# Cross-attention in fp32r parts: the second batch's query projection two key tiles earlier, and four low parts made by GpSimd

## The chip, the cores and the metric

The kernel runs on one core of a Trainium2 chip. The metric is the device time of one execution in microseconds (us), the median of several runs. Its engines are named as in the profile: PE is TensorE (PEld its weight loads), DVE is VectorE, ACT is ScalarE, POOL is GpSimd, SP is SyncE, which here only issues DMAs. SPq and POOLq stand for the DMA issues of SP and POOL.

## The reference

Eight batches; 512 queries and 1601 keys of width 256; 16 heads of width 16.

```
q_ = (x @ Wq + bq);  k_ = (ctx @ Wk + bk);  v_ = (ctx @ Wv + bv)        # split into 16 heads
scores = einsum('bqhd,bkhd->bhqk', q_, k_) / sqrt(16)
attn = softmax(scores)
out = einsum('bhqk,bkhd->bqhd', attn, v_) @ Wo + bo
return layernorm(x + out) * ln_g + ln_b
```

## The kernel before

**High and low parts.** Every operand of a projection or of the scores is split into a high part (rounded to fp32r) and a low part (the value less its high part), and a product is a sum of three matmuls (high by high, low by high, high by low). ACT makes high parts by copying, and a subtraction makes the low part. For the first batch that subtraction is DVE's: `ctx_low(j)` for the four column pieces of the context (402, 402, 400 and 400 columns in two halves, so 128x804 or 128x800 elements), `q_low(m)` for the two halves of the projected queries, `keys_low(j)` for the first head pair's keys, and one for each group of weights.

**Units and tiles.** Four heads are a group, a unit is a group of a batch (32 units), a unit has 13 key tiles of 128 keys (the last 65). The main loop walks over 32 x 13 = 416 tiles, two in a pass: four score matmuls a tile (L1141), four exponentials on ACT (L782), the probabilities times the values (L1175). The shift of the softmax, each query's largest score, must be known before a unit's scores, so PE computes them a unit ahead, on the high and low parts without the shift (L1051 and L1058), and DVE reduces them (L896 and L899). A reduction's result is turned by PE (L1063), written by DVE (L907, L933) and put by SP into rows of the queries by four small DMAs (`place_shift`, L421).

**The order.** A planner writes one list of items: maxima, turns, projections (`pq` queries, `pk` keys, `pv` values, `fk` and `gk` the first batch's first group of heads), output projections. Items before the main loop are done in list order, those in it stand in gaps between the score matmuls. A projection of the next batch goes to a fixed tile of the batch: `pk` of its first half at tiles 16, 18, 20 and 22, and so on. Items of tiles s and s+1 are handed out at the even s. `pq` stands at tiles 1 and 2 in all batches but the first, where `LATE_QUERIES` moves it. All items share four PSUM banks (the ring). PE waits for the engine that took the item before in the bank; each engine takes its items in list order.

**Around the change.** In the first batch the second batch's queries are projected (L1072), copied by ACT to `whole` (L720), split by POOL (L565, L568) and stored to `qparts` in four DMAs by POOL (L576). `whole` is then reused for the second batch's keys: ACT's first copy of them (L732) waits until the four have landed (`q_written`, L727), and ACT's later exponentials are queued behind it. `whole` was used just before for the first batch's second half of keys, whose store (`kparts`, L581) ACT awaits before the queries' copy (L719), and SP before it loads the third group's operands (L476, `load_kq(0, 2)`). SP's list after that is `load_v(0, 2)`, `place_shift(1)`, `load_kq(0, 3)`, `load_v(0, 3)`, the loads of the third batch's x and context.

**At the start** POOL clears two key buffers, waits for the context, issues three small loads (`bo_row` and two more) and has nothing to do until the first low part of L612. DVE does, in this order: `ctx_low(0)`, `ctx_low(1)`, `q_low(0)`, `keys_low(0)`, `ctx_low(2)`, `keys_low(1)`, `ctx_low(3)`, `keys_low(2)`, four maxima, `keys_low(3)`, `q_low(1)`, the low part of Wv, and then maxima among the rest. PE's `fk` j waits for `ctx_low(j)`.

Of the kernel before, what the change touches and what calls it, by code (L numbers as in the profile page):

```python
# [5 lines left out]
F32 = mybir.dt.float32  # L6
F32R = mybir.dt.float32r
BF16 = mybir.dt.bfloat16
ALU = mybir.AluOpType
# [5 lines left out]
BATCHES, QUERIES, DIM = 8, 512, 256  # L15
# [4 lines left out]
HALVES = DIM // P  # L20
# [15 lines left out]
HI, LO = 0, 1  # L36
# [6 lines left out]
KWIDE = [402, 402, 400, 400]  # L43
KFIRST = [sum(KWIDE[:j]) for j in range(4)]
KPIECES = len(KWIDE)
# [43 lines left out]
FIRST_KEYS = KPIECES - 1  # L89
# [13 lines left out]

LATE_QUERIES = 9


def of_batch(it, b):
# [92 lines left out]
def xattn_kernel(nc, xT_in, ctxT_in, columns_in, x, Wq, Wk, Wv, Wo, bo, ln_g, ln_b, out):  # L202
    plan = Plan()
# [5 lines left out]
    with ExitStack() as stack:  # L209
# [3 lines left out]
        def sem(name):  # L213
            return stack.enter_context(nc.semaphore(name))
# [4 lines left out]
        wparts = [sb(f"wparts{n}", [P, 3, HALVES, DIM], F32R) for n in (HI, LO)]  # L219
# [8 lines left out]
        ctx_in = sb("ctx_in", [P, HALVES, KP], F32)  # L228
# [66 lines left out]
        keys_ones = [sem(f"keys_ones{g}") for g in range(GROUPS)]  # L295
        weights_hi = sem("weights_hi")
        weights_lo = sem("weights_lo")
        x_loaded = sem("x_loaded")
        ctx_loaded = sem("ctx_loaded")
        first_ctx_loaded = [sem(f"first_ctx_loaded{n}") for n in range(2)]  # L300
# [65 lines left out]
        def took(n):  # L366

            return (plan.act_number if plan.items[n][0] in BY_ACT else plan.dve_number)[n] + 1
# [4 lines left out]
        def _(sp):  # L373
# [73 lines left out]
                                     (q_high0 if part == HI else q_whole0)[src, 0:QUERIES]  # L447
                                     ).then_inc(first_q_placed[p], 16)
            sp.wait_ge(first_q_high, HALVES)
            sp.wait_ge(first_q_low, HALVES)  # L450
            store_first_q()
            sp.wait_ge(first_k_low, KPIECES)
            store_first_k()
# [17 lines left out]
            load_v(0, 0)  # L471
            place_shift(0)
            load_v(0, 1)
            sp.wait_ge(first_lo, 1 + KPIECES)
            load_ctx(1)
            sp.wait_ge(k_written[1], 16 * KQ_STORES)  # L476
            sp.wait_ge(keys_ones[2], 1)
# [54 lines left out]
        def _(pool):  # L532
# [6 lines left out]
                               pattern=[[-1, P]], channel_multiplier=1).then_inc(ident_made, 1)  # L539
            for g in range(1, GROUPS - 1):  # L540
                pool.memset(keys[g][:, :, :].bitcast(F32), 1.0).then_inc(keys_ones[g], 1)
            pool.wait_ge(first_ctx_loaded[1], 16)
            for t, v in ((bo_row, bo), (g_row, ln_g), (b_row, ln_b)):
                pool.dma_start(t[:, :], v.partition_broadcast(P)).then_inc(rows_loaded, 16)

# [116 lines left out]
        def _(act):  # L662
# [107 lines left out]
                elif it[0] in BY_ACT:  # L770
                    take(n)

            act.wait_ge(weights_lo, 2)
            act.wait_ge(pair_low, 2 * KPIECES)

            def exps(s, h):
# [57 lines left out]
        def _(dve):  # L834
# [15 lines left out]
            def ctx_low(j):  # L850
                cols = slice(KFIRST[j], KFIRST[j] + KWIDE[j])
                dve.wait_ge(first_hi, 2 + j)
                dve.tensor_tensor(ctxT[LO][:, :, cols], ctx_in[:, :, cols], ctxT[HI][:, :, cols].bitcast(F32),
                                  ALU.subtract).then_inc(first_lo, 1)

            def q_low(m):
                cols = slice(m * QUERIES, (m + 1) * QUERIES)
                dve.wait_ge(act_took, took(plan.at["pq", 0, m]))
                dve.tensor_tensor(q_whole0[:, cols].bitcast(F32R), q_whole0[:, cols], q_high0[:, cols], ALU.subtract
                                  ).then_inc(first_q_low, 1)  # L860

            def keys_low(j):
                n = plan.at["fk", 0, j]
                cols = slice(KFIRST[j], KFIRST[j] + KWIDE[j])
                dve.wait_ge(item_made, n + 1)
                dve.wait_ge(first_k_made, j + 1)
                for i in range(2):
                    rows = slice(TILE * i + 2 * HD, TILE * (i + 1))
                    made = dve.scalar_tensor_tensor(  # L869
                        out=keys[0][rows, 0, cols], in0=bank_of(n)[rows, 0:KWIDE[j]], scalar=bk_rows[rows, 0:1],  # L870
                        in1=keys[0][rows, 0, cols].bitcast(F32), op0=ALU.add, op1=ALU.subtract)
                made.then_inc(dve_took, 1)
# [7 lines left out]

            ctx_low(0)
            ctx_low(1)
            q_low(0)
            keys_low(0)
            ctx_low(2)
            keys_low(1)
            ctx_low(3)
            keys_low(2)

            def take(n):  # L890
                it = plan.items[n]
                bank = bank_of(n)
                dve.wait_ge(item_made, n + 1)
                if it[0] == "Y":
                    _, u, p, t, c, i = it
                    dve.tensor_reduce(mx[u % 2][:, i, p, t, c:c + 1], bank, AX.X, ALU.max).then_inc(dve_took, 1)  # L896
                elif it[0] == "R":
                    _, u, p, i = it
                    dve.tensor_reduce(mx[u % 2][:, i, p, :, WIDE],  # L899
                                      bank[:, 0:QTILES * EVEN].rearrange("p (t k) -> p t k", t=QTILES)[:, :, 0:REST],  # L900
                                      AX.X, ALU.max).then_inc(dve_took, 1)
                elif it[0] == "m":
                    u = it[1]
                    if u >= 2:
                        b, g = divmod(u - 2, GROUPS)
                        dve.wait_ge(shift_placed[g], 16 * 4 * (b + 1))
                    dve.tensor_copy(negT[u % 2][HI][:, :], bank[0:SHIFTS, 0:P]).then_inc(neg_high, 1)  # L907
                elif it[0] == "o":
                    _, b, t = it
                    if t == 0 and b + 2 < BATCHES:  # L910

                        dve.wait_ge(ctx_split, CTX_STEPS * (b + 2))
                    o = bank.rearrange("p (h w) -> p h w", w=32)
                    dve.reciprocal(rden[:, t, :], o[:, :, HD]).then_inc(rden_ready, 1)
                    dve.wait_ge(rden_ready, QTILES * b + t + 1)
                    dve.tensor_tensor(o_norm[:, t, :, :], o[:, :, 0:HD],
                                      rden[:, t, :].unsqueeze(2).to_broadcast([P, HEADS, HD]), ALU.mult
                                      ).then_inc(dve_took, 1)
                elif it[0] == "fk":
                    keys_low(it[2])  # L920
                    q_low(1)
                    dve.wait_ge(weights_hi, 2)
                    dve.tensor_tensor(wparts[LO][:, 2, :, :], w_in[:, 2], wparts[HI][:, 2, :, :].bitcast(F32),
                                      ALU.subtract).then_inc(weights_lo, 1)
                else:
                    _, b, t = it
                    dve.wait_ge(resid_ready, QTILES * b + t + 1)
                    dve.tensor_tensor(y[:, t, :], bank[:, 0:DIM], y[:, t, :], ALU.add).then_inc(dve_took, 1)
# [99 lines left out]
        def _(pe):  # L1028
            terms = [(k, pair) for k in range(HALVES) for pair in PRODUCTS]

            def item(n):
# [42 lines left out]
                elif it[0] == "pk":  # L1074
                    _, b, m, j = it
                    if b:
                        pe.wait_ge(ctx_split, CTX_STEPS * b)
                    else:
                        pe.wait_ge(first_lo, 1 + KPIECES)
                    cols = slice(KFIRST[j], KFIRST[j] + KWIDE[j])  # L1080
                    for k_mm, (k, (pw, px)) in enumerate(terms):
                        mm = pe.matmul(bank[:, 0:KWIDE[j]], wparts[pw][:, 1, k, m * P:(m + 1) * P],  # L1082
# [1 line left out]
                elif it[0] in ("fk", "gk"):  # L1084
# [1 line left out]
                    p = 0 if it[0] == "fk" else 1  # L1086
                    pe.wait_ge(rows_hi, HALVES)
                    pe.wait_ge(rows_lo, HALVES)
                    pe.wait_ge(first_lo, 2 + j)
                    cols = slice(KFIRST[j], KFIRST[j] + KWIDE[j])  # L1090
                    for k_mm, (k, (pw, px)) in enumerate(terms):
                        mm = pe.matmul(bank[:, 0:KWIDE[j]], wk_rows[pw][:, k, p, :], ctxT[px][:, k, cols],
# [1 line left out]
                elif it[0] == "pv":  # L1094
                    _, b, j = it
                    if b == 0 and j == 0:
                        pe.wait_ge(weights_lo, 2)
                    for kt in range(VTILES * j, min(VTILES * (j + 1), KTILES)):
                        w = P if kt < FULL else REST
                        i = kt - VTILES * j  # L1100
# [182 lines left out]
```

## Time and profile before

| | us |
|---|---|
| median of 3 runs | 1315.29 |
| the three runs | 1312.72, 1315.29, 1320.73 |
| the profiled execution, by the same clock | 1314.95 |
| its span from first to last instruction | 1313.1 |

Times within the span count from its first instruction. 1.85 us of the execution lie outside the span. In a timeline a row is start, duration, engine, line, operation, output and inputs, how many instructions it merges, and in brackets the idle time ahead of it with what ended it. The granted clock is 1.00 where TensorE runs at 2.4 GHz and 0.50 where it runs at 1.2 GHz.

### The profile page before, as it was taken

To read this page: it belongs to the slowest core of one execution; us is meant where nothing else is said; L and a number is where in the kernel's file an instruction comes from. 1 tells how busy PE (TensorE), PEld (TensorE's weight loads), DVE (VectorE), ACT (ScalarE), POOL (GpSimd) and SP (SyncE) were. 2 spreads that over 40 slices of the span, in tenths; PEclk is the share of its full clock that TensorE was granted. 3 is DMA by queue.
4 is the path that set the end of the run, shared out by engine and by line. 5 is a ranking of instruction groups with operands and counts; after the bars stand their busy time and mean duration, and the time that the engine had idled before them with its cause. 6 is when DMAs were issued, how large, how long until landed. Compare 5 with 4: busy or idle time off the path is not lost.

```text
span 1313.1 us, 22788 instructions
## 1 busy us (share of the span) xinstructions
PE 1270.1 (97%) x8604; PEld 599.3 (46%) x8604; DVE 1096.0 (83%) x1976; ACT 983.4 (75%) x1894; POOL 414.6 (32%) x345
## 2 busy tenths in 40 slices
PE   7998899999999999999999999999999999999997
PEld 6643454445444444444544445444444445434323
DVE  7787688898888988898788988889888988899942
ACT  4356678778787778777787787877778778787875
POOL 3662202724054330725018140453307251011201
PEclk8989899999999999999999999999999999999989
DMA  4667082923737356552828337372464517362000
GB/s 147 167 188 189 13 147 98 175 97 77 155 93 146 99 100 149 99 115 83 150 98 154 110 79 140 103 158 86 102 161 85 113 33 141 107 134 35 31 2 17
DMA packets 49334, 143.67 MB, mean 109 GB/s; under 512 B 13604, under 2 KB 16164, under 8 KB 49220
## 3 DMA queue, kind: packets, MB, share of 16 engines
q1 hardware_dynamic: 34248, 101.94, 34.6%
q0 software_dynamic: 14832, 40.27, 12.0%
q8 instruction: 68, 1.11, 0.4%
q14 instruction: 42, 0.34, 0.1%
q10 hardware_dynamic: 144, 0.00, 0.0%
HBM read 87.84 MB, written 53.35 MB: 108 GB/s over the span
## 4 chain that ended last, share of the span: by engine, by line
PE 82%; DVE 9%; ACT 3%; DMA 3%; issue 2%; POOL 1%; SPq 0%; DVEq 0%; ACTq 0%; POOLq 0%
PE psum L1175 27%; PE psum L1141 25%; PE psum L1051 8%; DVE mx L896 6%; PE psum L1102 6%; PE psum L1082 6%; PE psum L1058 2%; PE psum L1072 2%; ACT probs L782 1%; ACT probs L791 1%; PE psum L1122 1%; PE psum L1109 1%; DMA qparts<-whole 1%; DMA kparts<-whole 1%; DMA qrys<-qparts 1%
## 5 line engine op out<-in xcount | busy, mean ns | idle before, releaser
L896 DVE TENSOR_REDUCE mx<-psum 128x1 f32<-128x512 f32 x1536 | 973.4, 683 | 142.1 <-PE psum L1051 141.4
L782 ACT ACTIVATE probs<-psum 128x512 f32<-128x512 f32 x1600 | 843.0, 599 | 211.5 <-PE psum L1141 211.0
L1141 PE MATMUL psum<-qrys,keys 50*128 50x512 f32 x1600 | 556.1, 440 | 13.1 <-ACT probs L782 13.0
L1051 PE MATMUL psum<-keys,qrys 48*128 48x512 f32 x1536 | 539.8, 442 | 5.9 <-DVE keys L869 1.4
L1141 PEld LDWEIGHTS psum<-qrys,keys 50*128 50x128 f32 x1600 | 256.9, 183 | 434.9 <-ACT probs L782 393.1
L1175 PE MATMUL psum<-probs,vals 128*17 128x512 f32 (+1 forms) x3328 | 443.4, 605 | 3.0 <-ACT probs L791 1.2
L1051 PEld LDWEIGHTS psum<-keys,qrys 48*128 48x128 f32 x1536 | 244.0, 186 | 26.7 <-DVE mx L896 9.0
L565 POOL TENSOR_TENSOR high<-whole,zero 128x1604 fp32r<-128x1604 f32 (+1 forms) x22 | 56.2, 2552 | 504.2 <-ACT whole L732 468.0
L1175 PEld LDWEIGHTS psum<-probs,vals 128*17 128x17 f32 (+1 forms) x3328 | 55.3, 95 | 136.1 <-issue 110.7
L594 POOL TENSOR_TENSOR rstd<-mv,eps 128x1 f32<-128x1 f32 x32 | 6.6, 205 | 294.7 <-DVE mv L951 219.3
L1102 PE MATMUL psum<-wparts,ctxT 128*128 128x256 f32 (+1 forms) x624 | 88.4, 289 | 3.7 <-DVE negT L933 3.7
L1082 PE MATMUL psum<-ctxT,wparts 128*128 128x402 f32 (+1 forms) x384 | 90.0, 371 | 0.4 <-DVE mx L896 0.2
L1102 PEld LDWEIGHTS psum<-wparts,ctxT 128*128 128x128 f32 (+1 forms) x624 | 76.5, 184 | 20.4 <-DVE mx L896 11.7
L1082 PEld LDWEIGHTS psum<-ctxT,wparts 128*128 128x128 f32 x384 | 68.1, 194 | 23.6 <-DVE mx L896 14.3
L568 POOL TENSOR_TENSOR whole<-whole,high 128x1604 fp32r<-128x1604 f32 (+1 forms) x22 | 71.1, 3230 | 1.7
L899 DVE TENSOR_REDUCE mx<-psum 128x4 f32<-128x260 f32 x128 | 51.4, 423 | 22.0 <-PE psum L1058 20.5
L744 ACT ACTIVATE v_stage<-psum 128x256 f32<-128x256 f32 (+1 forms) x104 | 34.7, 382 | 42.1 <-PE psum L1102 42.1
L1058 PE MATMUL psum<-keys,qrys 48*128 48x66 f32 x512 | 63.9, 267 | 0.4
L1058 PEld LDWEIGHTS psum<-keys,qrys 48*128 48x128 f32 x512 | 60.1, 189 | 5.7 <-DVE mx L896 3.8
L732 ACT ACTIVATE whole<-psum,columns 128x402 f32<-128x402 f32 (+1 forms) x60 | 35.8, 596 | 27.8 <-PE psum L1082 20.2
L561 POOL TENSOR_TENSOR ctxT<-ctx_in,ctxT 128x3208 fp32r<-128x3208 f32 x7 | 49.6, 7080 | 0.5
L557 POOL TENSOR_TENSOR ctxT<-ctx_in,zero 128x3208 fp32r<-128x3208 f32 x7 | 38.7, 5531 | 0.0
(101 smaller groups left out, 609.8 us busy)
## 6 DMA issues: line engine op xcount, KB each, us to landing
keys<-kparts SPq DMA_DIRECT2D x62, 401.0 KB, 8.7
vunits<-v_stage SPq DMA_DIRECT2D x8, 1768.0 KB, 6.1
vals<-vunits SPq DMA_DIRECT2D x32, 442.0 KB, 4.8
keys<-kparts SPq DMA_DIRECT2D x62, 200.5 KB, 7.1
kparts<-high POOLq DMA_DIRECT2D x15, 802.0 KB, 8.1
kparts<-whole POOLq DMA_DIRECT2D x15, 802.0 KB, 10.1
ctx_in<-in_ctxT SPq DMA_DIRECT2D x7, 1604.0 KB, 6.7
qrys<-qparts SPq DMA_DIRECT2D x62, 128.0 KB, 8.8
```

What stands on the lines that cost most here:

```text
L561: pool.tensor_tensor(ctxT[LO][:, :, :], ctx_in[:, :, :], ctxT[HI][:, :, :].bitcast(F32), ALU.subtract).then_inc(ctx_split, 1)
L565: pool.tensor_tensor(high[:, 0:width], whole[:, 0:width], zero[:, 0:1].to_broadcast([P, width]), ALU.add).then_inc(made_high, 1)
L568: pool.tensor_tensor(whole[:, 0:width].bitcast(F32R), whole[:, 0:width], high_f32[:, 0:width], ALU.subtract).then_inc(made, 1)
L782: act.activation(probs[0:rows, s % PBUFS, h * BANK:(h + 1) * BANK], s_bank[n % SBANKS][0:rows, :], ACT.Exp, scale=SCALE).then_inc(probs_re ...
L896: dve.tensor_reduce(mx[u % 2][:, i, p, t, c:c + 1], bank, AX.X, ALU.max).then_inc(dve_took, 1)
L899: dve.tensor_reduce(mx[u % 2][:, i, p, :, WIDE], bank[:, 0:QTILES * EVEN].rearrange("p (t k) -> p t k", t=QTILES)[:, :, 0:REST], AX.X, ALU ...
L1051: mm = pe.matmul(bank, qrys[g][rows, p, t * P:(t + 1) * P], keys[g][rows, p, c * BANK:(c + 1) * BANK], start=True, stop=True)
L1058: mm = pe.matmul(bank[:, t * EVEN:(t + 1) * EVEN], qrys[g][rows, p, t * P:(t + 1) * P], keys[g][rows, p, WIDE * BANK:WIDE * BANK + EVEN], ...
L1082: mm = pe.matmul(bank[:, 0:KWIDE[j]], wparts[pw][:, 1, k, m * P:(m + 1) * P], ctxT[px][:, k, cols], start=(k_mm == 0), stop=(k_mm == len(t ...
L1102: mm = pe.matmul(bank[0:w, i * DIM:(i + 1) * DIM], ctxT[pc][:, k, kt * P:kt * P + w], wparts[pw][:, 2, k, :], start=(k_mm == 0), stop=(k_m ...
L1141: pe.matmul(s_bank[n % SBANKS][0:w, :], keys[g][rows, p, kt * P:kt * P + w], qrys[g][rows, p, :], start=True, stop=True).then_inc(scores_r ...
L1175: mm = pe.matmul(o_bank[32 * h:32 * h + VW, :], vals[g][0:w, kt, h, :], probs[0:w, s % PBUFS, h * BANK:(h + 1) * BANK], start=(kt == 0), s ...
```

## The change

Two edits. `LATE_QUERIES` goes from 9 to 7: the two query projections of the second batch stand at tiles 7 and 8 in place of 9 and 10, so they are handed out in the passes that begin at tiles 6 and 8 and not 8 and 10. And four subtractions move from DVE to POOL: `ctx_low(2)`, `ctx_low(3)`, `q_low(1)` and the low part of Wv, in this order, ahead of POOL's three small loads. New semaphores tell of them, and PE, ACT and SP wait on these.

```diff
-LATE_QUERIES = 9
+LATE_QUERIES = 7
...
-            sp.wait_ge(first_q_low, HALVES)
+            sp.wait_ge(first_q_low, 1)
+            sp.wait_ge(rest_q_low, 1)
             store_first_q()
...
-            sp.wait_ge(first_lo, 1 + KPIECES)
+            sp.wait_ge(first_lo, 3)
+            sp.wait_ge(rest_lo, KPIECES - 2)
             load_ctx(1)
...
-            pool.wait_ge(first_ctx_loaded[1], 16)
+            for j in range(2, KPIECES):
+                cols = slice(KFIRST[j], KFIRST[j] + KWIDE[j])
+                pool.wait_ge(first_hi, 2 + j)
+                pool.tensor_tensor(ctxT[LO][:, :, cols], ctx_in[:, :, cols], ctxT[HI][:, :, cols].bitcast(F32),
+                                   ALU.subtract).then_inc(rest_lo, 1)
+            pool.wait_ge(act_took, took(plan.at["pq", 0, 1]))
+            pool.tensor_tensor(q_whole0[:, QUERIES:2 * QUERIES].bitcast(F32R), q_whole0[:, QUERIES:2 * QUERIES],
+                               q_high0[:, QUERIES:2 * QUERIES], ALU.subtract).then_inc(rest_q_low, 1)
+            pool.wait_ge(weights_hi, 2)
+            pool.tensor_tensor(wparts[LO][:, 2, :, :], w_in[:, 2], wparts[HI][:, 2, :, :].bitcast(F32), ALU.subtract
+                               ).then_inc(wv_low, 1)
             for t, v in ((bo_row, bo), (g_row, ln_g), (b_row, ln_b)):
                 pool.dma_start(t[:, :], v.partition_broadcast(P)).then_inc(rows_loaded, 16)
...
-            act.wait_ge(weights_lo, 2)
+            act.wait_ge(wv_low, 1)
...
             ctx_low(0)
             ctx_low(1)
-            q_low(0)
-            keys_low(0)
-            ctx_low(2)
-            keys_low(1)
-            ctx_low(3)
-            keys_low(2)
+            q_low()
+            for j in range(FIRST_KEYS):
+                keys_low(j)
...
                 elif it[0] == "fk":
                     keys_low(it[2])
-                    q_low(1)
-                    dve.wait_ge(weights_hi, 2)
-                    dve.tensor_tensor(wparts[LO][:, 2, :, :], w_in[:, 2], wparts[HI][:, 2, :, :].bitcast(F32),
-                                      ALU.subtract).then_inc(weights_lo, 1)
...
-                    pe.wait_ge(first_lo, 2 + j)
+                    if j < 2:
+                        pe.wait_ge(first_lo, 2 + j)
+                    else:
+                        pe.wait_ge(rest_lo, j - 1)
...
                     if b == 0 and j == 0:
-                        pe.wait_ge(weights_lo, 2)
+                        pe.wait_ge(wv_low, 1)
```

## Rows read from the trace of the kernel before

**Rows 1.** The page, busy time of each engine over the span.
```profile
PE 1270.1 (97%) x8604; PEld 599.3 (46%) x8604; DVE 1096.0 (83%) x1976; ACT 983.4 (75%) x1894; POOL 414.6 (32%) x345
```

**Rows 2.** Waits of ACT: line, waited for, us in total, times, longest.
```profile
ACT whole L732 <- DMA qparts<-whole: 6.9, 1, 6.9
```

**Rows 3.** The chain that ended last, in order of time: start, us, what.
```profile
25.07 0.69 DVE o_out L859
...
27.74 1.94 PE psum L1082 x6
...
118.18 15.47 DMA qparts<-whole
```

**Rows 4.** Timeline of ACT, first 135 us.
```profile
13.64 0.88 ACT L677 ACTIVATE ctxT<-ctx_in 128x800 fp32r<-128x800 f32 x1
...
102.76 0.69 ACT L720 ACTIVATE whole<-psum,columns 128x512 f32<-128x512 f32 x1 [0.63 <-PE psum L1072]
...
110.96 0.69 ACT L720 ACTIVATE whole<-psum,columns 128x512 f32<-128x512 f32 x1 [1.09 <-PE psum L1072]
...
133.76 0.60 ACT L732 ACTIVATE whole<-psum,columns 128x402 f32<-128x402 f32 x1 [6.90 <-DMA qparts<-whole]
```

**Rows 5.** Timeline of DVE at the start.
```profile
15.20 0.99 DVE L853 TENSOR_TENSOR ctxT<-ctx_in,ctxT 128x800 fp32r<-128x800 f32 x1
...
18.57 1.29 DVE L869 SCALAR_TENSOR_TENSOR keys<-psum,columns,keys 32x400 fp32r<-32x400 f32 x2
...
26.39 2.49 DVE L896 TENSOR_REDUCE mx<-psum 128x1 f32<-128x512 f32 x4
```

**Rows 6.** Timeline of PE: start, first batch, then the same tiles later.
```profile
16.34 1.32 PE L1092 MATMUL psum<-ctxT,keys 128*128 128x400 f32 x6 [2.17 <-DVE ctxT L853]
...
27.14 0.49 PE L1051 MATMUL psum<-keys,qrys 48*128 48x512 f32 x1 [1.15 <-DVE mx L896]
...
104.29 0.47 PE L1051 MATMUL psum<-keys,qrys 48*128 48x512 f32 x1 [0.68 <-DMA qrys<-qparts]
...
117.45 0.50 PE L1141 MATMUL psum<-qrys,keys 50*128 50x512 f32 x1
...
125.65 1.37 PE L1082 MATMUL psum<-ctxT,wparts 128*128 128x402 f32 x6
...
147.40 1.36 PE L1082 MATMUL psum<-ctxT,wparts 128*128 128x400 f32 x6
...
290.14 1.37 PE L1082 MATMUL psum<-ctxT,wparts 128*128 128x402 f32 x6
...
301.60 1.36 PE L1082 MATMUL psum<-ctxT,wparts 128*128 128x400 f32 x6
```

**Rows 7.** POOL's groups by shape: busy us, mean ns.
```profile
L552 POOL TENSOR_TENSOR xT<-x_in,xT 128x1024 fp32r<-128x1024 f32 x7 | 16.6, 2376 | 0.5
...
L612 POOL TENSOR_TENSOR whole<-whole,high 128x400 fp32r<-128x400 f32 x2 | 2.1, 1037 | 2.3 <-ACT whole L706 2.3
```

**Rows 8.** Timeline of POOL: its first low part.
```profile
26.78 1.04 POOL L612 TENSOR_TENSOR whole<-whole,high 128x402 fp32r<-128x402 f32 x1 [13.48 <-ACT whole L706]
```

**Rows 9.** DMA issues by line: count, KB each, median us to landing.
```profile
qparts<-whole POOLq DMA_DIRECT2D x14, 256.0 KB, 9.3
...
qrys<-o_out SPq DMA_DIRECT2D x12, 32.0 KB, 2.0
```

**Rows 10.** Timeline of SP's DMA issues, first batch.
```profile
92.36 0.79 SPq L406 DMA_DIRECT2D keys<-kparts  x2
...
109.23 2.66 SPq L421 DMA_DIRECT2D qrys<-negT  x4
```

**Rows 11.** Stretches: us, busy time of each engine, PEclk, DMA share, GB/s.
```profile
29.00:30.00 1.00, 1.00 (x5) 0.42 (x3) 0.00 (x0) 0.29 (x1) 0.00 (x0) 0.50 0.53 178
...
130.00:135.00 5.00, 0.11 (x2) 0.11 (x2) 0.00 (x0) 1.24 (x3) 0.00 (x0) 0.57 0.39 160
135.00:140.00 5.00, 5.00 (x19) 1.93 (x20) 2.48 (x4) 3.03 (x7) 0.00 (x0) 0.50 0.00 0
```

More of the change, by code:

```diff
@@ L297, in xattn_kernel @@
         weights_lo = sem("weights_lo")
+        wv_low = sem("wv_low")
+        rest_lo = sem("rest_lo")
+        rest_q_low = sem("rest_q_low")
         x_loaded = sem("x_loaded")
@@ L854, in ctx_low, with q_low @@
                                   ALU.subtract).then_inc(first_lo, 1)
-            def q_low(m):
-                cols = slice(m * QUERIES, (m + 1) * QUERIES)
-                dve.wait_ge(act_took, took(plan.at["pq", 0, m]))
+            def q_low():
+                cols = slice(0, QUERIES)
+                dve.wait_ge(act_took, took(plan.at["pq", 0, 0]))
                 dve.tensor_tensor(q_whole0[:, cols].bitcast(F32R), q_whole0[:, cols], q_high0[:, cols], ALU.subtract
@@ L1078, in item @@
                     else:
-                        pe.wait_ge(first_lo, 1 + KPIECES)
+                        pe.wait_ge(first_lo, 3)
+                        pe.wait_ge(rest_lo, KPIECES - 2)
                     cols = slice(KFIRST[j], KFIRST[j] + KWIDE[j])
```

## The prediction

> **What bounds the kernel now.** I read the page's busy times first: PE is busy for 97% of the span, DVE for 83%, ACT for 75% [rows 1]. With PE that full, an edit pays where PE idles or runs slowly. I then read the list of waits for waits that occur once and are long, and one stands out: ACT's copy L732 waits 6.9 us, one time, for the DMA that stores the low half of the queries [rows 2]. The chain that ended last shows the same DMA from 118.18 for 15.47 us as one of its longest pieces, and before that the start, where DVE's work stands in it from 25.07 [rows 3]. So two places matter, the first 30 us and the stretch from 110 to 147 us, and the timelines of these tell the rest.
>
> **The stall.** The copy of the second query half ends its wait at 110.96, and POOL's last store is issued at 118.18: 7.22 us for the copy, two passes of POOL and the issues. It lands 15.47 us later, at 133.65 [rows 3, 4]. ACT has been free for L732 since 133.76 - 6.90 = 126.86 [rows 4]. ACT's exponentials are queued behind that copy, PE's score matmuls wait for those, and TensorE is nearly idle from 130 to 135. What follows is worse than the wait: the granted clock is 0.50 in the next five us, the lower of the two levels, with PE busy all of that time [rows 11]. The whole price is read from two equal distances. From the first to the third key projection PE takes 147.40 - 125.65 = 21.75 us here, and 301.60 - 290.14 = 11.46 us at the same tiles of the next batch [rows 6]. The stall costs 10.29 us, 6.90 of wait and 3.39 of slow clock.
>
> **Edit 1, part by part.** Both query projections go one pass ahead. (a) The one that stood in the pass of tile 8 goes to the pass of tile 6, the one of tile 10 into the vacated place. PE's work is the same, six matmuls each; the first is paid two tiles earlier and given back two tiles later, so 0. (b) In the vacated place the copy stood at 102.76 [rows 4]. It will stand later by one projection in front of it (six matmuls of 512 columns; six of 402 take 1.37 us [rows 6], which makes 1.74, and I take 1.7), and earlier by what the start gives, 1.05 (below): 103.4. (c) POOL has been free since it split the context, so the last store is issued at 103.4 + 7.22 = 110.6. (d) It lands by 119.9 with the median landing of this store, 9.3 us [rows 9], by 126.1 with the 15.47 of this one [rows 3]. (e) ACT will want to reuse `whole` at 126.86 less the start's 1.05 and 0.5 of the next item: 125.3. With the median there are 5.4 us to spare, with the long landing 0.8 are missing. I take the median, because the long landing came with four large loads of SP issued before the store (SP's shift rows at 109.23 take 2.66 us, and all of its loads follow [rows 10]), and now the store is issued ahead of nearly all of them. Gain 10.3, between 9.3 and 10.3.
>
> The Trainium skill, "DMA: Bandwidth & Descriptors", section "Issuing engines are not separate DMA queues", says that DMAs started by SP, ACT or GpSimd run on the same 16 engines and interleave. That speaks against the full gain: SP's loads from 112 on would stretch the store even though it was issued first, the sum would go by the 15.47 us and lose 0.8 us; this trace has no case of a store issued first.
>
> (f) The moved copy of the first query half waits for the keys' store (L719), which SP saw landed at 92.36 [rows 10]. Four tiles and two projections take 11.46 us [rows 6], so two tiles alone about 4.4; ACT comes to it at 102.76 - 4.4 = 98.4, and both shift with the start: 6 us to spare, 0. (g) PE stood 0.68 us for the operands of the third group at 104.29 [rows 6]. With 1.7 us of projection in front of it PE comes there after they have landed; 0.5 gained, between 0 and 0.68. (h) SP's `place_shift(1)`, issued from 109.23 [rows 10], moves by +1.7 - 1.05 - 0.5, so not at all, and its last row is issued by 111.4. PE needs it for the second unit's first score, at 117.45 before [rows 6], now at 115.9. A 32 KB DMA from SP lands in 2.0 us at the start [rows 9], so the rows are there by 113.4. Cost 0; what it is without that cover is the second rival.
>
> **Edit 2, part by part.** (a) DVE's `q_low(1)` and low part of Wv stand between 25.07 and 26.39, in the chain, with maxima waiting behind them [rows 3, 5]. Without them the maxima begin 1.32 us earlier. PE idles 1.15 us in front of 27.14 for the first of these [rows 6]. Its next piece in the chain, the second key projection at 27.74 [rows 3], waits for the second of them and can then follow the matmul before it. I take 1.2. (b) `ctx_low(2)` and `ctx_low(3)` take DVE 0.99 us each [rows 5]. That time becomes idle: `keys_low(2)`, which they preceded, waits for PE's `fk` 2, and this for `ctx_low(2)`. ACT's high part ends at 13.64 + 0.88 = 14.52 [rows 4]. DVE took up the low part only at 15.20, behind `keys_low(0)`, and ended at 16.19 [rows 5]; POOL can begin at 14.6. No row has POOL on 800 columns with this operation. By two pieces of 400 it takes 2.07 us, by 1024 columns in 2.376 us it takes 1.86 [rows 7]; it ends between 16.45 and 16.67. PE followed the low part by 0.15 us and ran to 17.66 [rows 6], so now to 17.9 or 18.1. ACT's copy and a handover take 0.7 after that, and `keys_low(2)` starts at 18.6 to 18.8 against 18.57 [rows 5]. I take 0.15 lost, between 0 and 0.25. (c) `ctx_low(3)` on POOL ends by 18.8. PE's `fk` 3 needs it, but also a bank that DVE's first maximum frees, and that follows `keys_low(2)`, which ended at 19.86 [rows 5]: 0. (d) The last two subtractions of 512 columns take POOL 1.2 us each by the row of 1024, to 21.1; three issues of the small loads follow, to 23. POOL's next work came at 26.78, after 13.48 us idle [rows 8]: covered. DVE's bias needs the small loads, and it stands in the list behind four `pk` items, the first of which POOL takes up at 26.78. SP's store of the first queries, which waits for `q_low(1)`, comes at 20 and not at 26; queued behind it on SP is the store of the first keys, which waits for POOL's low parts from 26.78 on. These cost 0. Sum of edit 2: -1.2 + 0.15 = -1.05, between -0.8 and -1.3. PE, POOL and DMA work down to the main loop is a chain of handovers, so the gain is kept.
>
> **Sum.** -10.3 - 0.5 - 1.05 = -11.85. The profiled execution took 1314.95, 0.34 under the median of 1315.29, so no correction is made: 1303.1, 0.93% under the median. I take 1% as about what a measurement of this kernel can tell from no change; 1% faster is 1302.1, one us from the forecast.
>
> **The rivals.** First, **the clock at the start holds.** At 29 us the granted clock is 0.50 again [rows 11], soon after the 1.15 us that PE idled for DVE. That idle goes. If the clock then stays at its upper level, two key projections of 1.94 us run in 1.37 [rows 3, 6] and 1.1 us more is gained, or 1.5 with the maxima between them: 1301.6. For it: the idle and the fall lie together. Against: the clock had been at the lower level before that too, and when it rises relative to these items differs from run to run. The Trainium skill, "TensorE: Matmul & The Clock Gate", section "What's actually happening", says that the throttled state is the default and that activity releases it; by that rule the denser start gives the 1301.6. I see no row that decides.
>
> Second, **the shift rows land late** (the other side). In the new order SP's four shift DMAs run while the query store is in flight; before, they ran with empty queues. If they land with the end of the store and this takes 15.47 us, at 126.1, PE waits from 115.9 on for 10.2 us, and the clock costs another 3.4: 13.6 lost against 11.85 gained, 1316.7, slower than before. It decides from a landing at about 124 on; at 120 the loss is 4 to 7 and the time 1307 to 1310. Against it: they are 4 KB each, and the same rows are placed 32 times without PE's waits naming them once.
>
> Third, **the edit moves the stall and doesn't remove it.** `whole` has three users in a row, and the copy of the queries now comes 5 us sooner after the keys' store. If that store lands 6 us and more after its 92.36, or the query store lands with 15.47 us and some more, ACT stands again, for 1 to 3 us, with the clock's price from there on: 1305 to 1308. For it: the same 16 DMA engines. Against: the 6 and 5.4 us to spare.
>
> Fourth, **POOL's slower low part stands on the path** and DVE's gain is spent elsewhere: edit 2 gives 0, and the time is 1304.2.
>
> **How the numbers follow.** Forecast 0.52 at 1303.1, its own range 1301 to 1305 by the terms' bounds and by the run-to-run difference of when the clock rises after a stall. Clock rival 0.20 at 1301.6, down to 1299 if a further stretch at the lower clock goes too. Fourth rival 0.11 at 1304.2. Third 0.10 at 1306. Second 0.07, from 1308 to 1317. The range 1299 to 1309 leaves out less than 2 in 10. Faster by over 1%, under 1302.1: the clock rival and nearly half of the forecast, 0.44. Slower by over 1%, over 1328: only a stall longer than any worked out here, 0.03. Within 1%: 0.53.
>
> **What would show it.** In the profile after, ACT's wait for the query store is gone from the list of waits, the granted clock is 1.00 from 125 to 150 us, and the first to the third key projection of the second batch are 11.5 us apart. The second query copy stands near 103.4. The first maxima after `keys_low(3)` follow it at once. POOL's low parts take 1.9 to 2.1 us each. The forecast is wrong if PE waits for shift rows, or ACT for the keys' store, near 98 us; if a stretch at the lower clock appears where there was none; or if the 10.29 us was partly paid for by work that the wait hid.

## The result, and the profile after

| | before | after |
|---|---|---|
| median of 20 runs each, us | 1319.40 | 1309.69 |
| lowest and highest, us | 1312.07 to 1324.92 | 1300.91 to 1313.64 |
| profiled execution, us (span) | 1314.95 (1313.1) | 1308.14 (1306.3) |
| ratio, 95% interval | | 0.9922 (0.9906 to 0.9938) |

The change makes the kernel faster by 0.78%, about 10.3 us of 1319.4. The forecast was 1303.1, which is 0.9907 of the 1315.29 it started from, at the edge of the interval. But 1309.69 lies 0.7 us above the range, and the profile shows that the near agreement of the ratios is luck: it comes from two errors that cancel. A part of the level is not the change at all: the kernel before, run 20 times, has a median 4.1 us above that of its first three. The two profiled executions differ by 6.8 us only, because the one of before lies 4.5 us under its median and the one after 1.6 under its own.

I cut the two profiled spans at two events, the first score matmul of the main loop and the third key projection of the second batch, and set the cuts beside the forecast.

| stretch, us | before | after | difference | forecast |
|---|---|---|---|---|
| start to the main loop | 76.05 | 74.56 | -1.49 | -1.05 |
| from there to the third key projection ("segment") | 71.35 | 67.16 | -4.19 | -10.8 |
| the rest of the span | 1165.7 | 1164.6 | -1.1 | 0 |

So the segment, where 10.8 us were to be gained, gained 4.2 in the profiled executions. Busy times of the page are as they were [rows 1]:

```profile
PE 1270.2 (97%) x8604; PEld 601.0 (46%) x8604; DVE 1092.9 (84%) x1972; ACT 983.7 (75%) x1894; POOL 420.9 (32%) x349
```

In the waits after, the row of [rows 2] is gone and a new one has come, of PE for the shift rows that SP puts into the queries (L425 is L421 of before, L1155 is L1141):

```profile
PE psum L1155 <- DMA qrys<-negT: 2.0, 1, 2.0
```

The chain that ended last, after, no longer holds the query store [rows 3]; in its place, at nearly the same time, stand the shift rows:

```profile
106.99 0.69 DVE mx L910
107.86 0.61 DVE mx L910
108.57 0.64 SPq L425
109.25 0.63 SPq L425
109.92 6.58 DMA qrys<-negT
116.64 0.47 PE psum L1155
```

The last of the four rows has been issued by 109.92 and lands 6.58 us later, where I had counted 2. What else was in flight is seen in the timelines after, of POOL (the split and the store of the queries):

```profile
103.11 1.89 POOL L582 TENSOR_TENSOR high<-whole,zero 128x1024 fp32r<-128x1024 f32 x1 [8.95 <-ACT whole L737]
105.08 2.38 POOL L585 TENSOR_TENSOR whole<-whole,high 128x1024 fp32r<-128x1024 f32 x1
107.76 0.63 POOL L593 DMA_DIRECT2D qparts<-high  x1 [0.30 <-POOL whole L585]
...
109.56 0.60 POOL L593 DMA_DIRECT2D qparts<-whole  x1
```

and of SP (shift rows, then its first loads):

```profile
107.89 2.66 SPq L425 DMA_DIRECT2D qrys<-negT  x4
110.65 4.44 SPq L410 DMA_DIRECT2D keys<-kparts  x2
```

The four issues of the store and the four of the rows fall into the same 2.8 us. Before, the rows went out from 109.23 and the last store at 118.18 [rows 3, 10]. PE's timeline after shows what came of it:

```profile
113.55 1.05 PE L1189 MATMUL psum<-probs,vals 128*17 128x512 f32 x8
116.64 0.47 PE L1155 MATMUL psum<-qrys,keys 50*128 50x512 f32 x1 [2.04 <-DMA qrys<-negT]
...
128.53 2.38 PE L1093 MATMUL psum<-ctxT,wparts 128*128 128x402 f32 x6
...
136.01 1.37 PE L1093 MATMUL psum<-ctxT,wparts 128*128 128x402 f32 x6
...
141.72 1.36 PE L1093 MATMUL psum<-ctxT,wparts 128*128 128x400 f32 x6
```

PE stands 2.04 us, and the first key projection, 12 us later, still takes 2.38 us where it took 1.37 before [rows 6]. The windows after say why (the column behind POOL's is the granted clock):

```profile
116.00:118.00 2.00, 1.36 (x14) 0.68 (x14) 0.82 (x2) 0.86 (x2) 0.00 (x0) 1.00 1.14 219
118.00:120.00 2.00, 2.00 (x16) 0.74 (x8) 1.98 (x4) 2.00 (x5) 0.00 (x0) 0.74 1.00 145
120.00:125.00 5.00, 5.00 (x24) 2.51 (x24) 2.51 (x6) 2.51 (x6) 0.00 (x0) 0.50 1.02 152
125.00:130.00 5.00, 5.00 (x19) 2.44 (x19) 3.00 (x5) 2.45 (x5) 0.00 (x0) 0.50 1.02 274
130.00:133.00 3.00, 3.00 (x15) 1.01 (x14) 1.29 (x2) 1.68 (x3) 0.00 (x0) 0.57 1.00 415
133.00:136.00 3.00, 3.00 (x24) 1.11 (x20) 2.18 (x4) 1.92 (x4) 0.00 (x0) 1.00 0.09 36
```

Some two us after the wait the clock goes to its lower level, and it stays there for about 14 us with PE busy in all of them. From the first to the third key projection it is now 13.19 us, not the 11.5 of the forecast.

At the start, DVE's timeline after has the first maxima behind `keys_low(3)` at once, as forecast, but not earlier than the 26.39 of [rows 5]:

```profile
19.90 1.28 DVE L886 SCALAR_TENSOR_TENSOR keys<-psum,columns,keys 32x400 fp32r<-32x400 f32 x2 [3.22 <-PE psum L1061]
...
25.09 1.29 DVE L886 SCALAR_TENSOR_TENSOR keys<-psum,columns,keys 32x400 fp32r<-32x400 f32 x2 [1.39 <-PE psum L1061]
26.41 2.50 DVE L910 TENSOR_REDUCE mx<-psum 128x1 f32<-128x512 f32 x4
```

`keys_low(2)` itself is 1.33 us later than in [rows 5]. POOL's two pieces of the context take 1.89 and 1.91 us (the timeline after has them in one row), a little over 1.86, and PE waits for the first, as its own timeline shows in the fence behind:

```profile
14.80 3.74 POOL L552 TENSOR_TENSOR ctxT<-ctx_in,ctxT 128x800 fp32r<-128x800 f32 x2 [7.78 <-ACT ctxT L694]
18.46 1.30 POOL L555 TENSOR_TENSOR o_out<-o_out 128x512 fp32r<-128x512 f32 x1
```

```profile
16.83 2.34 PE L1106 MATMUL psum<-ctxT,keys 128*128 128x400 f32 x6 [2.45 <-POOL ctxT L552]
...
27.75 1.37 PE L1093 MATMUL psum<-ctxT,wparts 128*128 128x402 f32 x6
```

In this execution `fk` 2 begins 0.49 us later than in [rows 6] and runs at the lower clock, 2.34 us in place of 1.32, and that uses up what DVE no longer does. PE's pause ahead of the second key projection is gone, and that runs in 1.37 us, against 1.94 in [rows 3]. The granted clock is at its upper level there, where [rows 11] has 0.50; a window after:

```profile
28.00:30.00 2.00, 2.00 (x11) 1.49 (x11) 1.33 (x3) 1.13 (x3) 1.04 (x1) 1.00 0.33 127
```

But it had been at the lower level before, from 16.5 to 27. Ahead of the main loop the lower level takes some 10 us in both profiled executions, so these two don't show a gain by the clock at the start.

### The profile page after: what moved, and what is told of

Its sections match the earlier page's. It is cut to its first block, busy times and chain, and to the rows that moved or that the text cites. A ratio compares the mean times of both kernels' runs of the same rounds, so it can differ in the third digit from the quotient of the medians.

```text
span 1306.3 us, 22789 instructions
## 1 busy us (share of the span) xinstructions
PE 1270.2 (97%) x8604; PEld 601.0 (46%) x8604; DVE 1092.9 (84%) x1972; ACT 983.7 (75%) x1894; POOL 420.9 (32%) x349
## 4 chain that ended last, share of the span: by engine, by line
PE 84%; DVE 10%; ACT 3%; issue 2%; DMA 1%; POOL 0%; SPq 0%; POOLq 0%; DVEq 0%; ACTq 0%
PE psum L1189 27%; PE psum L1155 26%; PE psum L1061 8%; DVE mx L910 8%; PE psum L1116 6%; PE psum L1093 6%; PE psum L1068 3%; PE psum L1082 2%; ACT probs L808 1%; ACT probs L799 1%; PE psum L1123 1%; PE psum L1136 1%; PE psum L1106 1%; PE psum L1197 1%; PE psum L1130 1%
## 5 line engine op out<-in xcount | busy, mean ns | idle before, releaser
L1155 PE MATMUL psum<-qrys,keys 50*128 50x512 f32 x1600 | 555.8, 440 | 9.1 <-ACT probs L799 6.9
L1155 PEld LDWEIGHTS psum<-qrys,keys 50*128 50x128 f32 x1600 | 257.0, 183 | 430.2 <-ACT probs L799 385.8
```

What stands on the lines that cost most here:

```text
L1155: pe.matmul(s_bank[n % SBANKS][0:w, :], keys[g][rows, p, kt * P:kt * P + w], qrys[g][rows, p, :], start=True, stop=True).then_inc(scores_r ...
```

## The experiments

The theory after the result: edit 1 takes away the stall with its whole price, but the shift rows, issued together with the query store, land late and give a part of it back through a wait of PE and the clock that falls after it. The rivals: SP's own large loads behind the rows delay them; the loss is not the rows' but the clock's habit in this stretch; or edit 1 was never worth 10 us. All experiments compute the whole reference. A ratio is that of a kernel to the kernel before, run in turn on the same chip (three chips in all), with its 95% interval; a median is that of 6 runs, or of 11 or 12 where it is said.

**Edit 1 alone** (before, with one line):

```diff
-LATE_QUERIES = 9
+LATE_QUERIES = 7
```

> The kernel before with LATE_QUERIES = 7 alone; the four subtractions stay on DVE. Theory (shift rows behind the query store): ACT's wait of 6.9 us for the query store is gone, PE waits instead about 2 us for the shift rows of the second unit, followed by a stretch at the lower clock that costs some 4 us; 4 to 9 us faster than before, ratio 0.993 to 0.997. Rival (edit 2 brought the rows late by moving all of the start): no wait for the shift rows, 10 to 11 us faster, ratio 0.992. Rival (edit 1 gives nothing beyond what the shift rows cost): ratio 0.998 to 1.000.

Measured: 1314.40 us (12 runs), ratio 0.9979 (0.9955 to 1.0004). PE's wait for the rows is there without edit 2, in the chain of this kernel:

```profile
122.18 7.33 DMA qrys<-negT
129.65 0.47 PE psum L1141
```

7.33 us to land, a wait of 3.0 us, and a segment of 69.44 us against 71.35; the profiled execution is the slowest of the twelve, 1322.56 us. So edit 1 alone kept some 3 of its 10.3 us, at most 6 by the interval.

**Edit 2 alone** (after, with `LATE_QUERIES` back at 9):

> The changed kernel with LATE_QUERIES back at 9; the four subtractions are POOL's. Theory: ACT's wait of about 6.9 us for the query store stands as before, no wait for shift rows, and the start gives 1.0 to 1.5 us: ratio 0.9988 to 0.9992. Rival (POOL's slower low part takes back what DVE gains, and the difference in the two profiles was when the clock rose): ratio 0.9995 to 1.0005. Rival (the start alone accounts for more, since the clock holds more often): ratio 0.997.

Measured: 1313.18 us (12 runs), ratio 0.9973 (0.9949 to 0.9998), 3.6 us less than before (0.3 to 6.7). ACT's old wait stands, in the waits of this kernel:

```profile
ACT whole L749 <- DMA qparts<-whole: 6.8, 1, 6.8
```

The segment is 71.08 us, as before. Edit 2 doesn't touch it.

**The store held back until the rows have landed** (after, with a wait of POOL):

```diff
             def store_q(b):
+                if b == 1:
+                    pool.wait_ge(shift_placed[1], 16 * 4)
```

> The changed kernel; POOL issues the query store only after the second unit's shift rows have landed. Theory (the rows wait behind the store's packets): with empty DMA queues the four rows land within 3 us of the last issue, PE's wait for them is gone; the store is issued some 3 us later, beside the loads of the fourth group, and lands between 122 and 128 us, so ACT may wait 0 to 4 us for it: 0 to 6 us faster than the changed kernel. Rival (the rows are late because of SP's own loads issued right behind them): the rows still land 6 us after their last issue and PE still waits 2 us; time as the changed kernel or slower.

Measured: 1305.16 us (11 runs), ratio 0.9915 (0.9888 to 0.9942). The chain of this kernel:

```profile
115.04 0.63 SPq L425
115.71 1.75 DMA qrys<-negT
...
118.00 1.80 POOL qparts L595 x3
119.80 12.17 DMA qparts<-whole
```

and its timeline of SP:

```profile
113.69 2.65 SPq L425 DMA_DIRECT2D qrys<-negT  x4
116.44 0.85 SPq L410 DMA_DIRECT2D keys<-kparts  x2
```

The same four rows, with the same loads of SP right behind them, land in 1.75 us once the store is not there, and PE doesn't wait. So it is the store and not SP's loads. SP's first two loads take it 0.85 us to issue here and 4.44 us in the kernel after, so SP's own issuing is held up as well. The segment falls to 62.37 us. The price shows too: the store comes at 119.80, behind SP's loads, and takes 12.17 us; in the chain ACT's copy (L751) follows it at 132.08.

**The store ahead of the rows** (after, with the projections one more pass ahead):

```diff
-LATE_QUERIES = 7
+LATE_QUERIES = 5
```

> The changed kernel with LATE_QUERIES = 5: both query projections one more pass ahead (tiles 4 and 6). Theory (rows behind the store): the store is issued near 103 us, before the shift rows at 108, and has mostly landed when they are issued; PE's wait for them is gone, ACT may wait about 1 us for the keys' store near 92 us; 3 to 7 us faster than the changed kernel, ratio to before 0.987 to 0.990. Rival (SP's own loads delay the rows): PE's wait of 2 us stays, time as the changed kernel, ratio 0.992. Rival (the keys' store becomes the stall): ACT waits several us near 92 us, slower than the changed kernel.

Measured: 1302.92 us, ratio 0.9896 (0.9860 to 0.9933). POOL's timeline of this kernel, its last store:

```profile
105.93 0.60 POOL L593 DMA_DIRECT2D qparts<-whole  x1
```

SP's timeline of this kernel:

```profile
111.25 2.65 SPq L425 DMA_DIRECT2D qrys<-negT  x4
114.01 0.85 SPq L410 DMA_DIRECT2D keys<-kparts  x2
```

and PE's, the three key projections:

```profile
126.04 1.37 PE L1093 MATMUL psum<-ctxT,wparts 128*128 128x402 f32 x6
...
131.77 1.37 PE L1093 MATMUL psum<-ctxT,wparts 128*128 128x402 f32 x6
...
137.50 1.36 PE L1093 MATMUL psum<-ctxT,wparts 128*128 128x400 f32 x6
```

The rows go out 5 us after the store, nobody waits for them, and the projections stand 11.46 us apart from first to third, as those of the next batch do [rows 6]. The segment is 61.08 us: 10.27 less than before, where the forecast had 10.29 for the stall. The kernel after lacks 6.08 us of that: 2.04 of wait, and 4.04 that I put down to the lower clock. The comparison is not clean, since the clock falls in this kernel too, from 106 to 110 without any wait for rows. Four kernels below, whose clock stays up from 93 us at the latest to the third key projection, have segments of 59.37 to 59.61; against these the kernel after lacks 7.6 to 7.8 us.

**The same without edit 2** (before, with `LATE_QUERIES = 5`; where its text speaks of three passes and of two, two is right):

> The kernel before with LATE_QUERIES = 5 alone: both query projections three passes... two passes ahead of before, all four subtractions on DVE. Theory (the query store now clears before the shift rows, and edit 2 is worth 1 to 4 us of its own): no wait for the query store, none for shift rows; 10 to 12 us faster than before, ratio 0.991 to 0.9925; 1 to 4 us slower than the same tiles with POOL's parts. Rival (edit 2 is worth nothing where no shift row waits): the same time as with POOL's parts, ratio 0.9896. Rival (without edit 2 the rows wait even at these tiles): PE's wait of 2 us stays and the ratio is 0.996.

Measured: 1307.38 us (12 runs), ratio 0.9927 (0.9902 to 0.9952), segment 61.03 us. This is the cleanest pair of the study: edit 1 alone at 7 and at 5 have intervals that just don't overlap, 0.9979 against 0.9927. Moved to 5, it gives 9.6 us (6.3 to 12.9); moved to 7, 2.8. What is next late at 5 is the keys' store, in the waits of this kernel:

```profile
ACT whole L720 <- DMA kparts<-whole: 0.8, 1, 0.8
```

**Which of the four subtractions counts** (both with `LATE_QUERIES = 5`). First, `q_low(1)` and the low part of Wv on POOL, the context's pieces on DVE as before:

```diff
-            for j in range(2, KPIECES):
-                ...
-                pool.tensor_tensor(ctxT[LO][:, :, cols], ...).then_inc(rest_lo, 1)
...
-            for j in range(FIRST_KEYS):
-                keys_low(j)
+            keys_low(0)
+            ctx_low(2)
+            keys_low(1)
+            ctx_low(3)
+            keys_low(2)
```

> LATE_QUERIES = 5; of the four subtractions only the second half of the queries and Wv are POOL's, the two context pieces are DVE's again, in their old places. Theory (DVE's 1.32 us in front of the maxima is the whole gain, the context pieces on POOL cost 0.15): as fast as with all four on POOL or 0.1 to 0.3 us faster, ratio 0.9895; the first maxima after the fourth key piece begin 1.3 us earlier than before. Rival (the context pieces matter, by what DVE has free for them): 1 us or more slower than with all four.

Measured: 1301.25 us, ratio 0.9883 (0.9854 to 0.9913). Second, only the context's pieces on POOL, the two small ones behind `keys_low(3)` on DVE as before:

> LATE_QUERIES = 5; only the two context pieces are POOL's, the second half of the queries and Wv are DVE's again behind the fourth key piece. Theory: no gain at the start, 0 to 0.3 us slower than with all four on DVE; ratio 0.991 to 0.9925; PE stands about 1 us again for the first maxima behind DVE's two subtractions. Rival (the context pieces carry the gain): as with all four on POOL, ratio 0.9896.

Measured: 1305.75 us, ratio 0.9913 (0.9884 to 0.9941). The order is none 0.9927, context 0.9913, all four 0.9896, small ones 0.9883, and all these intervals overlap. Three of the kernels were run side by side, and there the single runs tell more: with the small ones the mean time is 5.8 us less than with none (1.8 to 9.8, 95%), with the context's pieces 2.0 us less (-1.8 to 5.8). So the gain goes with the two small ones, and nothing speaks for the context's pieces on POOL. PE's wait ahead of `fk` 2 is 2.44 to 2.46 us in the six profiles where POOL makes those pieces, and 2.15 to 2.17 in six where DVE does, so they cost 0.3 us there.

**The place between** (`LATE_QUERIES = 6`, both projections in the pass of tile 6), with all four on POOL, with the two small ones, and with none (before, with 6):

> The changed kernel with LATE_QUERIES = 6: both query projections in the pass of tile 6. Theory (rows behind the store): the store is issued about 2.5 us sooner than in the changed kernel, near 105 us, and the rows from 107 or 108, so they land 1 to 3 us sooner than 6.6 us after their last issue; PE's wait for them shrinks from 2.0 us to 0 to 1, without or with the clock's fall: 2 to 6 us faster than the changed kernel, ratio 0.988 to 0.991. Rival (one longer gap of two projections starves ACT and DVE for 3 us): slower than with LATE_QUERIES = 5, as the changed kernel.

> LATE_QUERIES = 6 and only the second half of the queries and Wv on POOL. Theory (each of the two edits' gains in its best form so far adds up): ratio 0.987 to 0.989, the fastest kernel here or equal to LATE_QUERIES = 6 with all four on POOL. Rival (the ratios of 0.988 were the best draws of equal kernels): ratio 0.990 to 0.992.

> The kernel before with LATE_QUERIES = 6 alone. Theory (edit 2 is worth 1 to 4 us of its own): 1 to 4 us slower than the run beside it with two subtractions on POOL, ratio 0.990 to 0.993, no wait for the query store and none or under 1 us for shift rows. Rival (edit 2 is worth nothing): the same ratio as that run, within 0.001.

Measured: 1302.30 us, ratio 0.9883 (0.9854 to 0.9913); 1302.53 us, 0.9868 (0.9833 to 0.9904); 1309.22 us, 0.9892 (0.9851 to 0.9933). The six runs of the third are two of 1300.4 and 1301.0 us, with a mean granted clock of 0.99, and four of 1308.5 to 1311.3, with 0.98; at 6 the intervals don't tell what edit 2 is worth. At 6, no DMA of `qparts`, `kparts` or the shift rows is waited for, with 2.7, 2.5 and 4.8 us between the end of the store's last issue and the rows' first. The segments of the first two are 59.37 and 59.52 us. The third has 63.82, with the clock at its lower level in 109 to 113 and 126 to 133 and no wait of PE over 0.5 us ahead of these, so the clock can fall here without the rows. But such stretches are short. Of the 14 profiles five have one of 14 to 17.5 us that begins between 100 and 180 us, and these are the five in which the stall stands or PE waits for rows; in the other nine none is longer than 7.

**Filling PE's pauses at the start.** To see whether the rest is the clock's, 18 transposes that nobody reads were put into two pauses of PE before the main loop, into the kernel with 6 and two small subtractions, and into the kernel before:

```diff
             for n in plan.first:
+                if plan.items[n] == ("fk", 0, 2):
+                    keep_busy(13)
                 item(n)
             for n in plan.ahead:
+                if n == plan.ahead[3]:
+                    keep_busy(5)
                 item(n)
```

> As the run with LATE_QUERIES = 6 and two subtractions on POOL, and PE makes 13 transposes of the identity that nobody reads before the third key piece and 5 before the fourth first maximum, where it waits 2.2 and 0.9 us. Theory (the start's spread is the clock, which falls because PE pauses there): the granted clock stays 1.00 through the first 30 us, the key pieces there take 1.3 us and not 2.4, the main loop begins 2 to 5 us earlier and the runs spread less: 2 to 5 us faster. Rival (the pauses are not what lowers the clock): it falls near 18 us as before, the transposes then take 0.1 us more each, and the kernel is 0 to 3 us slower.

> The kernel before with the same 18 transposes in PE's pauses, nothing else. Theory (the pauses let the clock fall, and that is part of what edit 2 shows): clock 1.00 through the first 30 us, 2 to 5 us faster than before, ratio 0.996 to 0.9985, ACT's wait of 6.9 us for the query store stands. Rival: the clock falls near 18 us as before; ratio 1.000 to 1.002.

Measured: 1299.42 us, ratio 0.9845 (0.9815 to 0.9876), the lowest time and ratio of the study; and 1316.86 us (12 runs), ratio 0.9989 (0.9960 to 1.0017), not to be told from no difference. The runs of the first lie between 1298.2 and 1302.6 us, those of the same kernel without transposes between 1298.6 and 1308.7. Up to 24 us the two filled profiles are alike; then they differ at one place of the start. PE's timeline of the first:

```profile
16.81 1.32 PE L1099 MATMUL psum<-ctxT,keys 128*128 128x400 f32 x6 [0.74 <-DVE ctxT L864]
...
25.30 0.49 PE L1058 MATMUL psum<-keys,qrys 48*128 48x512 f32 x1 [0.23 <-DVE mx L907]
25.89 1.36 PE L1089 MATMUL psum<-ctxT,wparts 128*128 128x402 f32 x6
```

of the second, with the two small subtractions on DVE ahead of those maxima:

```profile
26.37 0.79 PE L1051 MATMUL psum<-keys,qrys 48*128 48x512 f32 x1 [1.55 <-DVE mx L896]
27.09 2.38 PE L1082 MATMUL psum<-ctxT,wparts 128*128 128x402 f32 x6
```

and the windows, of the first:

```profile
24.00:30.00 6.00, 5.36 (x24) 3.46 (x23) 4.85 (x8) 3.15 (x6) 2.08 (x2) 1.00 0.50 150
```

of the second:

```profile
24.00:26.00 2.00, 0.52 (x2) 0.18 (x1) 1.94 (x4) 1.08 (x2) 0.77 (x1) 0.88 0.00 0
26.00:30.00 4.00, 3.63 (x9) 2.39 (x9) 2.11 (x4) 0.49 (x2) 0.48 (x1) 0.50 0.47 133
```

Where PE waits 1.55 us for DVE, the clock falls; where it waits 0.23, the clock stays up until 75 us. The main loop begins at 72.67 in the first and at 79.12 in the second. The other profiles mostly fit. Six of the 14 have that pause of PE for DVE, between the first two key projections, of 0.40 to 1.55 us. In three the clock is up and falls within it or some two us behind it, in two it is down already, and in one (`LATE_QUERIES = 5` without edit 2) it stays up. In the eight kernels where it is 0.23 us or nothing the clock, once up, stays up to 61 us at least.

## Why the prediction was right and wrong

**The step that failed is (h) of edit 1**, "Cost 0" for the shift rows. Both its times were near: the last row issued by 111.4 (it was 110.5), wanted at 115.9 (PE was ready at 114.6). Wrong was the landing of 2.0 us, a row of the start with no store beside it [rows 9]; it took 6.58. PE's wait for the rows is one of the signs of being wrong that the prediction lists. My second rival had this mechanism, for landings at about 120 a loss of 4 to 7 us and 1307 to 1310; I gave it 0.07 because the rows are small and had not been named in any wait. They land in 1.75 us with the store out of the way, in 6.58 and 7.33 us with it, and the wait is gone with the store 2.5 to 5 us ahead. Its cost in the profiled execution is 6.08 us against the kernel with 5, and up to 7.8 against others. The Trainium skill, "DMA: Bandwidth & Descriptors", section "Issuing engines are not separate DMA queues", has the rule that DMAs of different issuers share the engines and interleave; I turned it against the store alone. The trace is in keeping with it at the rows: 6.58 us beside POOL's store, 1.75 without.

**The stall's price was about right.** 10.29 us were read from two distances, with the 0.5 of (g) a segment of 60.56 us. In the seven kernels where the stall is gone and PE waits for no rows, but for those that hold the store back or have 6 without edit 2, it is 59.37 to 62.51, and 61.08 and 61.03 in the first two of them. That these two come so near is in part luck: each has a stretch of some 3.5 us at the lower clock, 106 to 110 and 105 to 108.5. The four without such a stretch have 59.37 to 59.61, 1.0 to 1.2 us under the forecast. Two waits of PE in this stretch of the kernel before are gone in these four, 0.68 us for the third group [rows 6] and 0.53 ahead of the second query projection; the sum had 0.5 of them. (a) holds with it.

**(b) to (f) held.** The second query copy stood at 102.35 (forecast 103.4), POOL's last store went out at 109.56 to 110.16 (110.6), and ACT waited neither for it nor for the keys' store; the store's last two DMAs landed in 7.1 and 8.9 us, so the median of 9.3 was the right choice. In the kernel that held the store back to 119.80, it took 12.17 us, so the long landing is indeed that of a store behind SP's loads. (f)'s spare time is seen to be used up at `LATE_QUERIES = 5`, where ACT waits 0.5 to 0.8 us for `kparts` in three of four kernels. Of (g), PE's wait for the third group is gone from the waits after; its 0.5 us can't be told by itself in the segments.

**Edit 2 was sized too small.** I had -1.05 us. Alone it gave -3.6 (0.3 to 6.7), which still takes in 1.05; on top of edit 1 at 7 the intervals with it and without it, 0.9922 and 0.9979, are apart, 7.5 us between their middles, of which 2.3 lie in the segments of the two profiles. The handover that I counted in (a) did not come earlier in the profiled execution, 26.41 against 26.39, because `fk` 2 had begun 0.49 us later and run at the lower clock, 1.02 us longer. The clock is not POOL's doing: in the kernel with 5 and no edit 2 `fk` 2 takes 2.34 us as well. The 0.15 us that (b) gave for POOL's slower piece is 0.3 by PE's waits. What edit 2 does is to take away a pause of PE for DVE and, in most profiles where the clock was up until then, the fall of the clock in it. This is my first rival, and it showed when the pauses ahead of it were filled: 79.12 against 72.67 at the main loop, one execution each. The single runs of edit 2 alone say the same. Of the 28 runs of before beside it, nine have a mean granted clock of 0.985 or more and take 1313.2 us in the mean, and eleven have 0.977 or less and take 1320.9 to 1325.1. Of the twelve with edit 2, six are in the first group, at 1311.9 us, and none in the second, the lowest being 0.979. At the higher clock edit 2 is worth 1.3 us, near the 1.05 of the sum; the rest is that the runs at the lowest clock are missing. So the term was sized by the 1.2 us of the pause, and the clock behind the pause was left to a rival. The Trainium skill, "TensorE: Matmul & The Clock Gate", section "What's actually happening", says that the throttled state is the default and activity releases it. The filled start agrees, 1.00 in all of 24 to 30 us; but the kernel after was at 0.50 in all of 120 to 130, with PE busy all that time.

**The sum.** In the ratio the two errors, about +6 to +8 of the rows and -2.5 to -6.5 of edit 2, leave little. In the time the level of before adds 4.1 us: three runs of a kernel whose runs lie between 1312 and 1325 don't settle its median, and the profiled execution, from which the sum started without a correction, lay as low. Without these 4.1 us the measured time would lie inside the range, with (h) as wrong as it is. The spread goes with the granted clock, run by run, as the 28 runs above show. In the 14 profiles, of 14 kernels, the main loop begins between 72.67 us, with 10 us of the first 90 at the lower clock, and 86.78 us, with 42.

**Open.** Why the rows wait behind the store, in the DMA engines or ahead of them, and what holds SP's next issue for 4.44 us, was not told apart. Nor was the size of edit 2 by itself to better than the intervals given, nor why the pause lowers the clock in some profiles and not in one, nor why the clock fell twice in the segment of the kernel with 6 and no edit 2, nor how much of the 0.9868 and 0.9845 apart is the transposes', since the intervals overlap.

## What to carry to other kernels

A DMA that is moved off a late place arrives at an earlier one: list every small transfer that is issued there and whose consumer has only a few microseconds, and price its landing from a row with the same traffic beside it, not from an empty stretch. Price a wait of TensorE by the distance between equal events, as here (10.29 us for a wait of 6.9), since the clock after it can cost more than the wait (4.04 us after one of 2.04). Work ahead of the path can be worth more than its own time where it makes TensorE pause and the clock falls after that; see whether the pause goes, not only whether the work does. Where runs spread by 1%, look at the granted clock of each run before a median of three is taken as the start of a sum.

## What the runs showed of the hardware

Four rows of 4 KB, issued by SP within the same 2.8 us (in a second kernel 4.2 us) as a 1 MB store by POOL, landed 6.58 (7.33) us after the last issue, and 1.75 us with the store held back; SP's next two issues took 4.44 (2.63) us in place of 0.85. The store's last DMA took 15.47 and 12.17 us to land where SP's loads were issued ahead of it, and 8.9 us or less in the kernel after, where it was issued ahead of them. After a wait of 2.04 us by PE the clock was at 0.50 for some 14 us with PE busy all that time. 18 transposes that do no work, 2.35 us of PE in two pauses, kept the clock at its upper level up to 75 us, in the one execution profiled, where they met no longer pause of PE behind them; where they did, it fell at 25.5 us.
